# Adjacency stage of a graph network: degree sums on four column tiles, and cutoff scaling of the edge gates on ScalarE

## The chip, the cores and the metric

The kernel runs on one core of one Trainium2 chip. The metric is the device time of one execution in microseconds (us), lower is better; the time before is the median of three runs.

## The reference, cut to what matters

A graph of 3125 nodes (48 features each) and 53125 edges goes through four message-passing layers. The stage at issue prepares two things that later layers use. The first is the adjacency matrix A, where A[s, d] counts the edges from s to d, and its column sums, the in-degrees (with one more for the loop that `gcn_conv` adds):

```python
deg = jax.ops.segment_sum(jnp.ones_like(d, dtype=h.dtype), d, num_segments=n)
dinv = jnp.where(deg > 0, jax.lax.rsqrt(deg), 0.0)
norm = dinv[s] * dinv[d]
```

The second is the gate of the last layer: a small network on 40 attributes of each edge, multiplied by a cutoff weight `cw` that depends on the edge alone.

```python
gate = jax.nn.silu(edge_attr @ W1.T + b1) @ W2.T + b2
cw = jnp.where(distances < CUTOFF, 0.5 * (jnp.cos(jnp.pi * distances / CUTOFF) + 1.0), 0.0)
msg = gate * h[dst] * (cw * mj)[:, None]
```

## The kernel before, in words

The code is written in Bass, engine by engine, with semaphores set by hand; each engine runs its instructions in program order. `adj` holds A in fp16: 128 partitions (source node modulo 128) by 25 tiles by 3136 destination columns.

**Windows.** The edges are sorted by destination, so a window of 16 destination columns gets its edges from 4 chunks of 128 edges. There are 196 windows. For each, VectorE (DVE) builds one-hot matrices: four TENSOR_SCALAR compares fill `mov`, the moving side (L709, one per chunk), and one TENSOR_TENSOR fills `sta`, the stationary side (L710). TensorE (PE) multiplies them, four accumulating matmuls of 400 columns (`window`, L1514), and ScalarE (ACT) copies the PSUM bank into `adj` (`evac_window`, L1298). `mov`, `sta` and the PSUM banks are doubled: DVE may build window w only when PE has done window w-2 (`win_done`), and PE may start w only when the one-hots stand (`onehots_built`) and w-2 is copied out (`win_evac`). GpSimd (POOL) prepares the compare keys, one group of four windows ahead.

**Pairs.** The gates go in 52 pairs of 512-edge blocks, a pair for every four windows; 49 pairs run beside the windows, the last three behind them. For pair i, PE runs `gate_hidden` (L1520, fp32, 512 columns), windows 4i and 4i+1, `gate_product` (L1526, eight fp32 passes of 96 columns), windows 4i+2 and 4i+3. ACT applies silu (L1304) between hidden and product, then copies the four windows out. The product is eight blocks of 48 gates per partition. DVE multiplies it by the cutoff in one TENSOR_TENSOR of 384 elements (`gate_out`, L716), one pair late: the product of pair i-1 is handled between windows 4i+1 and 4i+2, into one of two buffers `gst`. SyncE (SP) then stores the buffer (L386) and, in the same program order, loads the edge attributes two pairs ahead (L382), so an even pair's load is queued behind the store of the odd pair before it.

**Degrees.** The columns of `adj` fall into 7 groups of 448. `sum_degrees` (L1543) has the ones of `ones16[:, 0:1]` as a one-column stationary operand and `adj[:, k, ...]` of 25 tiles k as moving operand, and adds all 25 into row 0 of PSUM bank 6. The 25 matmuls of group c are spread over the seven pairs after the group's windows, 3 or 4 behind each pair's last window; pairs 0 to 6 have none. The last group's 25 stand together behind pair 49. ACT copies each sum row to `degrow` (L1313, L1326), and 25 tiny matmuls (L1566) turn the row into a column. PE and ACT run pairs 7 to 48 as a hardware loop of three turns of 14 pairs, DVE loops over two pairs; pairs 0 to 6 are written out on PE and ACT.

Behind the windows DVE runs a layernorm (from L752), whose square root is ACT's (L1332), then checks the degree sum, and the graph layers begin. Those layers multiply by `adj`; one of them also uses matmuls with a 32-column stationary operand on four column tiles of the array (`third_group`, L1698), between matmuls on the full array (L1628).

Of the kernel before, what the change touches and what calls it, by code (L numbers as in the profile page):

```python
# [83 lines left out]
def build(nc, d, out):  # L84
    with ExitStack() as ctx:
# [104 lines left out]
        degrow = H[0:1, 4224:4224 + 6 * SCW]  # L190
        degrow_end = dinv_q[0:1, 400:400 + SCW // 2].bitcast(F16)
# [423 lines left out]
        def _(dve):  # L615
# [16 lines left out]
            v.tensor_scalar(ident16, iota16, pidx[:, 0:1], None, ALU.is_equal).then_inc(s["ident_ready"], 1)  # L632
            v.tensor_copy(iota_rep, bc(iota16.unsqueeze(2), [P, P, WCH]))
# [85 lines left out]
            def windows_and_gates(i, slot, turn=None):  # L719
# [3 lines left out]
                if turn is not None:  # L723
                    gate_out(i - 1, 1 - slot, turn)
                window_onehots(i * 4 + 2, slot, 2)
                window_onehots(i * 4 + 3, slot, 3)

            windows_and_gates(0, 0)
            windows_and_gates(1, 1, 0)
            windows_and_gates(2, 0, 0)  # L730
            with dve.Fori(1, NWIN // 8) as n:
                windows_and_gates(n * 2 + 1, 1, n)
                windows_and_gates(n * 2 + 2, 0, n)
            gate_out(NPAIR - 4, 0, NPAIR // 2 - 2)
# [545 lines left out]
        def _(act):  # L1280
# [25 lines left out]
            def four_windows(i, par):  # L1306
                gate_silu(i, par)
                for k in range(4):
                    evac_window(i * 4 + k, k % 2)

            def degree_row(c):
                act.wait_ge(s["deg_mm"], c + 0)
                a.activation(degrow[:, bass.ds((c - 1) * SCW, SCW)], ps[0:1, 6, 0:SCW], ACT.Copy).then_inc(s["deg_row"], 1)  # L1313
# [3 lines left out]
            for i in range(SC):  # L1317
                four_windows(i, i % 2)
            with act.Fori(0, SC // 2) as cc:
                for j in range(2 * SC):  # L1320
                    four_windows(cc * (2 * SC) + (SC + j), (SC + j) % 2)
                    if j % SC == SC - 1:
                        degree_row(cc * 2 + (1 + j // SC))
            gate_silu(NPAIR - 3, 1)
            act.wait_ge(s["deg_mm"], SC)
            a.activation(degrow_end, ps[0:1, 6, 0:SCW], ACT.Copy).then_inc(s["deg_row"], 1)  # L1326
# [150 lines left out]
        def _(pe):  # L1477
# [59 lines left out]
            def sum_degrees(c, ks):  # L1537
# [4 lines left out]
                for k in ks:  # L1542
                    ins = mm(ps[0:1, 6, 0:SCW], ones16[:, 0:1], adj[:, k, bass.ds(c * SCW, SCW)], start=(k == 0), stop=(k == NT - 1))  # L1543
# [3 lines left out]
            pe.wait_ge(s["ones_ready"], 1)  # L1547
# [3 lines left out]
            with pe.Fori(0, SC // 2) as cc:  # L1551
# [386 lines left out]
```

## Time and profile before

| | us |
|---|---|
| median of 3 runs | 1633.16 |
| lowest and highest | 1631.23, 1653.43 |
| the profiled execution, its own time | 1638.74 |
| its span, first to last instruction | 1636.9 |
| mean granted TensorE clock in it | 0.958 |

The durations all come from the profiled execution. In its rows a matmul's duration is that of a pipelined instruction: back to back, the next one starts about half way through, so costs on PE are read from start to start. For the other engines the duration nearly is the pitch. Idle time in front of a group is given with what ended it.

### The profile page before, as it was taken

To read this page: it belongs to the slowest core of one execution; us is meant where nothing else is said; L and a number is where in the kernel's file an instruction comes from. 1 tells how busy PE (TensorE), PEld (TensorE's weight loads), DVE (VectorE), ACT (ScalarE), POOL (GpSimd) and SP (SyncE) were. 2 spreads that over 40 slices of the span, in tenths; PEclk is the share of its full clock that TensorE was granted. 3 is DMA by queue.
4 is the path that set the end of the run, shared out by engine and by line. 5 is a ranking of instruction groups with operands and counts; after the bars stand their busy time and mean duration, and the time that the engine had idled before them with its cause. 6 is when DMAs were issued, how large, how long until landed. Compare 5 with 4: busy or idle time off the path is not lost.

```text
span 1636.9 us, 30491 instructions
## 1 busy us (share of the span) xinstructions
PE 1410.6 (86%) x8976; PEld 901.3 (55%) x8976; DVE 1133.3 (69%) x3339; ACT 578.4 (35%) x960; POOL 945.4 (58%) x1273
## 2 busy tenths in 40 slices
PE   5899999989899899999999799569888888888874
PEld 3555555547566664477667777335444444444443
DVE  5899999975576576462524724469888878888877
ACT  0444444431312120110110832146555555555550
POOL 1222222277876677777776600477777777777760
PEclk9999999989999999997999889779999999999997
DMA  4211211120022511110000000373333333333340
GB/s 109 64 60 56 62 53 61 62 43 3 10 66 77 165 36 33 49 32 2 4 2 3 2 24 1 65 92 99 87 88 88 88 88 86 86 87 85 87 98 15
DMA packets 122146, 94.93 MB, mean 58 GB/s; under 512 B 54150, under 2 KB 110115, under 8 KB 121955
## 3 DMA queue, kind: packets, MB, share of 16 engines
q1 hardware_dynamic: 92818, 69.36, 15.2%
q0 software_dynamic: 27648, 24.55, 7.7%
q8 instruction: 46, 0.75, 0.2%
q10 hardware_dynamic: 1608, 0.06, 0.1%
q14 instruction: 26, 0.21, 0.0%
HBM read 72.76 MB, written 21.13 MB: 57 GB/s over the span
## 4 chain that ended last, share of the span: by engine, by line
PE 41%; POOL 24%; DVE 16%; issue 10%; DMA 3%; ACT 3%; POOLq 2%; ACTq 0%; DVEq 0%
POOL adj L610 23%; PE ps L1628 17%; DVE H L709 5%; PE ps L1514 3%; PE ps L1816 2%; PE ps L1520 2%; PE ps L1653 2%; PE ps L1543 2%; PE ps L1749 2%; DVE H L710 2%; DMA adj<-hv_nodes,H 2%; PE ps L1733 2%; ACT adj L1430 2%; POOLq L554 1%; PE ps L1686 1%
## 5 line engine op out<-in xcount | busy, mean ns | idle before, releaser
L587 POOL DMA_INDIRECT zst<-in_node_type,zix x416 | 422.5, 1016 | 160.4 <-issue 132.5
L1837 PE MATMUL ps<-adj 128*128 128x392 f16 x2496 | 437.5, 333 | 84.8 <-DVE adj L1207 84.7
L610 POOL DMA_INDIRECT adj<-hv_nodes,H x416 | 409.6, 985 | 130.8 <-issue 125.6
L1837 PEld LDWEIGHTS ps<-adj 128*128 128x128 f16 x2496 | 237.9, 99 | 256.0 <-DVE adj L1207 86.2
L1628 PE MATMUL ps<-adj,H 128*96 128x384 f16 (+3 forms) x1800 | 312.1, 332 | 4.5 <-ACT H L1355 4.5
L1628 PEld LDWEIGHTS ps<-adj,H 128*96 128x96 f16 (+1 forms) x1800 | 199.1, 113 | 105.4 <-issue 11.6
L709 DVE TENSOR_SCALAR H<-dinv_q,big 128x400 f16<-128x400 f16 x784 | 199.7, 314 | 27.5 <-PE ps L1514 27.4
L1514 PE MATMUL ps<-H 128*128 128x400 f16 x784 | 163.0, 340 | 21.3 <-DVE H L710 19.7
L556 POOL COPY big<-big 128x12 f32 x196 | 31.7, 201 | 225.6 <-DVE H L710 186.0
L1514 PEld LDWEIGHTS ps<-H 128*128 128x128 f16 x784 | 81.5, 117 | 105.8 <-issue 60.8
L1298 ACT ACTIVATE adj<-ps 128x400 f32 (+1 forms) x196 | 98.7, 504 | 113.8 <-PE ps L1514 110.2
L1201 DVE TENSOR_SCALAR adj<-adj,H 128x784 f16<-128x784 f16 x312 | 130.6, 421 | 0.0
L1207 DVE TENSOR_TENSOR adj<-adj 128x384 f16<-128x384 f16 x416 | 123.8, 359 | 0.9 <-ACT adj L1455 0.9
L1449 ACT ACTIVATE adj<-adj 128x192 f16<-128x192 f32 x104 | 37.7, 363 | 241.1 <-DVE adj L1237 241.1
L1222 DVE TENSOR_TENSOR adj<-ps,adj 128x256 f32<-128x256 f32 x104 | 44.1, 424 | 107.6 <-DMA adj<-hv_nodes,H 102.2
L1365 ACT ACTIVATE S<-ps 96x768 f32<-96x768 f32 (+3 forms) x24 | 19.7, 821 | 222.3 <-PE ps L1628 184.7
L1441 ACT ACTIVATE adj<-adj,H 128x784 f16<-128x784 f16 x104 | 97.0, 932 | 0.9 <-POOL adj L601 0.9
L1455 ACT ACTIVATE adj<-adj 128x768 f16<-128x768 f16 x104 | 87.6, 842 | 18.8 <-DVE adj L1242 15.0
L1445 ACT ACTIVATE adj<-adj 128x784 f16<-128x784 f16 x104 | 87.4, 840 | 0.0
L902 DVE TENSOR_REDUCE rtot<-adj 128x1 f32<-128x3136 f16 x25 | 84.5, 3408 | 0.3 <-DVE big L1072 0.2
L710 DVE TENSOR_TENSOR H<-S,big 128x512 f16<-128x512 f16 x196 | 81.6, 416 | 0.0
L1606 PE MATMUL ps<-adj 128*128 128x512 f16 x259 | 68.8, 410 | 2.8 <-DVE S L716 2.1
(344 smaller groups left out, 1809.7 us busy)
## 6 DMA issues: line engine op xcount, KB each, us to landing
adj<-type_src_rows SPq DMA_DIRECT2D x104, 119.0 KB
adj<-gate_edges SPq DMA_DIRECT2D x104, 96.0 KB
S<-in_edge_attr SPq DMA_DIRECT2D x104, 80.0 KB
zst<-in_node_type,zix POOLq DMA_INDIRECT x416
adj<-hv_nodes,H POOLq DMA_INDIRECT x416
gate_edges<-big SPq DMA_DIRECT2D x26, 192.0 KB, 2.1
gate_edges<-S SPq DMA_DIRECT2D x26, 192.0 KB, 2.0
relu<-big SPq DMA_DIRECT2D x6, 648.0 KB
```

Source lines behind the costliest of these rows:

```text
L587: g.indirect_dma_start(out=zst[:, j % 2, k:k + 1], out_offset=None, in_=d["node_type"][:, None], in_offset=bass.IndirectOffsetOnAxis(ap=zi ...
L610: g.indirect_dma_start(out=lh[:, b % LB, k, :], out_offset=None, in_=HV_d, in_offset=bass.IndirectOffsetOnAxis(ap=ldst[:, c:c + 1], axis=0 ...
L709: v.tensor_scalar(mov[:, par, k, :], iota_w, key[:, slot, j, k:k + 1], None, ALU.is_equal)
L710: v.tensor_tensor(sta[:, par, :, :], iota_rep, bc(lok[:, slot, j, :].unsqueeze(1), [P, P, WCH]), ALU.is_equal).then_inc(s["onehots_built"], 1)
L1201: return v.tensor_scalar(ohn[:, par, k, :], iota_b, lsrc[:, bass.ds(b * 4 + k, 1)], None, ALU.is_equal)
L1207: ins = v.tensor_tensor(mst[:, par, k, :, :].rearrange("p m (a z) -> p m a z", z=2), bc(hl2[:, par, k, :, :].unsqueeze(2), [P, C2P, SA // ...
L1298: a.activation(adj[:, :, bass.ds(w * WIN, WIN)], ps[:, par, 0:NT * WIN].rearrange("p (s x) -> p s x", x=WIN), ACT.Copy).then_inc(s["win_ev ...
L1441: a.activation(ohn[:, par, 3, :], iota_b, ACT.Abs, scale=-1.0, bias=lsrc[:, bass.ds(b * 4 + 3, 1)]).then_inc(s["l_apart"], 1)
L1455: a.activation(hl2[:, par, :, :, :], bc(hl[:, par, :, :].unsqueeze(3), [P, 4, C2P, 2]), ACT.Copy).then_inc(s["l_twin"], 1)
L1514: ins = mm(ps[:, par, 0:NT * WIN], sta[:, par, :, k], mov[:, par, k, :], start=(k == 0), stop=(k == WCH - 1))
L1628: ins = mm(ps[0:m1 - m0, bank + c, 0:hw], lhs, adj[:, t, QCOL[q] + c * hw:QCOL[q] + (c + 1) * hw], start=(t == 0), stop=(t == NT - 1))
L1837: ins = mm(ps[:, 2 * g_ + c, 0:SH], mst[:, par, k, 2 * FW * g_:2 * FW * (g_ + 1), :].rearrange("p m a -> p (m a)"), ohn[:, par, k, c * SH: ...
```

## The change

Two edits in the adjacency stage, and one that goes with them.

1. **Degree sums.** The stationary operand becomes `one_first`, 128 by 32, with ones in its first column and zeros elsewhere (one more DVE instruction in the preamble). Matmul k writes PSUM partitions 32(k mod 4) to 32(k mod 4)+31, so four matmuls in a row are on four different column tiles. The four partial sums stand in rows 0, 32, 64 and 96 of bank 6, the other rows are zero. ACT's copy now takes 128 partitions, and the turning matmuls contract over 128 partitions with the ones column, which adds the four up.
2. **Cutoff scaling.** `gate_out` for pairs 0 to 48 goes from DVE to ACT: eight ACTIVATE copies of 48 columns from PSUM, each with its own `scale=cw[:, ...]` column, two behind each window copy. DVE's `gate_out` stays for the last three pairs. DVE now waits for ACT's 49th `gate_out` before the layernorm.
3. **PE's loop is unrolled.** Pairs 7 to 48 become straight-line code on PE, with constant addresses and waits; ACT and DVE keep loops.

```diff
-        degrow = H[0:1, 4224:4224 + 6 * SCW]
+        degrow = H[:, 4224:4224 + 6 * SCW]
+        one_first = dinv_q[:, 208:224].bitcast(F16)
...
+            v.tensor_scalar(one_first, iota16[:, 0:32], 0.0, None, ALU.is_equal).then_inc(s["ones_ready"], 1)
...
-                if turn is not None:
-                    gate_out(i - 1, 1 - slot, turn)
                 window_onehots(i * 4 + 2, slot, 2)
...
-            gate_out(NPAIR - 4, 0, NPAIR // 2 - 2)
+            four_windows(0, 0)
+            with dve.Fori(0, NWIN // 8) as n:
+                four_windows(n * 2 + 1, 1)
+                four_windows(n * 2 + 2, 0)
+            dve.wait_ge(s["g_evac"], NPAIR - 1)
...
+            def gate_out(g, par, turn, j0=0, j1=8):
+                if j0 == 0:
+                    act.wait_ge(s["gate_done"], g + 3)
+                    if not (isinstance(turn, int) and turn == 0):
+                        act.wait_ge(s[f"gstored{par}"], turn * 16)
+                for j in range(j0, j1):
+                    ins = a.activation(gst[par][:, C * j:C * j + C], ps[:, 4 + par, 2 * C * (j % 4) + C * (j // 4):2 * C * (j % 4) + C * (j // 4) + C],
+                                       ACT.Copy, scale=cw[:, bass.ds(g * 8 + j, 1)])
+                if j1 == 8:
+                    ins.then_inc(s["g_evac"], 1)
...
                 for k in range(4):
                     evac_window(i * 4 + k, k % 2)
+                    if turn is not None:
+                        gate_out(i - 1, 1 - par, turn, 2 * k, 2 * k + 2)
...
-                a.activation(degrow[:, bass.ds((c - 1) * SCW, SCW)], ps[0:1, 6, 0:SCW], ACT.Copy).then_inc(s["deg_row"], 1)
+                a.activation(degrow[:, bass.ds((c - 1) * SCW, SCW)], ps[:, 6, 0:SCW], ACT.Copy).then_inc(s["deg_row"], 1)
...
+            gate_out(NPAIR - 4, 0, NPAIR // 2 - 2)
             gate_silu(NPAIR - 3, 1)
...
-                    ins = mm(ps[0:1, 6, 0:SCW], ones16[:, 0:1], adj[:, k, bass.ds(c * SCW, SCW)], start=(k == 0), stop=(k == NT - 1))
+                    j = 32 * (k % 4)
+                    ins = mm(ps[j:j + 32, 6, 0:SCW], one_first, adj[:, k, c * SCW:(c + 1) * SCW], start=(k < 4), stop=(k >= NT - 4))
...
-            with pe.Fori(0, SC // 2) as cc:
+            for cc in range(SC // 2):
...
-                ins = mm(ps[0:wd, 7, t:t + 1], row, ones16[0:1, 0:1], start=True, stop=True)
+                ins = mm(ps[0:wd, 7, t:t + 1], row, ones16[:, 0:1], start=True, stop=True)
```

On PE, behind a pair's last window, the program before has one degree matmul after another, each with a register instruction (ISA) for its address. L1514 is a window, L1520 the next pair's hidden layer.

```order
L1511 REGISTER_ALU
L1512 REGISTER_ALU
L1514 MATMUL ps<-H 128x400 x4
L1543 ISA
L1543 MATMUL ps<-adj,dinv_q 1x448
L1543 ISA
L1543 MATMUL ps<-adj,dinv_q 1x448
L1543 ISA
L1543 MATMUL ps<-adj,dinv_q 1x448
L1518 ISA
L1520 MATMUL ps<-S,wreg 128x512
```

In the changed program the same place has no register instruction; its lines are L1526 for a window, L1556 for the degrees and L1532 for the hidden layer.

```order
L1526 MATMUL ps<-H 128x400 x8
L1538 MATMUL ps<-wreg,S 128x96 x4
L1526 MATMUL ps<-H 128x400 x8
L1556 MATMUL ps<-adj,dinv_q 32x448 x4
L1532 MATMUL ps<-S,wreg 128x512
```

The number of degree matmuls and their place are the same; their output is 32 rows in place of one, and the register work is gone from PE.

On ACT, in its loop, a pair before is one silu (L1304) and four window copies (L1298).

```order
L1304 ACTIVATE S<-ps,wreg 112x512
L1297 ISA
L1298 ISA
L1298 ACTIVATE adj<-ps 128x25x16
L1297 REGISTER_ALU
L1298 ISA
L1298 ACTIVATE adj<-ps 128x25x16
```

After the change the silu is L1302, a window copy L1296 and a piece of the cutoff scaling L1310, which writes one of the two `gst` buffers (in `S` or in `big`).

```order
L1302 ACTIVATE S<-ps,wreg 112x512
L1295 ISA
L1296 ISA
L1296 ACTIVATE adj<-ps 128x25x16
L1306 REGISTER_ALU
L1310 ISA
L1310 ACTIVATE S<-ps,big 128x48
L1310 ISA
L1310 ACTIVATE S<-ps,big 128x48
L1295 REGISTER_ALU
L1296 ISA
L1296 ACTIVATE adj<-ps 128x25x16
```

Behind each window copy stand two scaling copies, each with a register instruction of its own, so the next window's copy is queued behind them.

## Rows read from the trace of the kernel before

**Rows 1.** The page: busy tenths of 40 slices (41 us each), and a group with its mean ns.
```profile
PE   5899999989899899999999799569888888888874
...
DVE  5899999975576576462524724469888878888877
ACT  0444444431312120110110832146555555555550
...
L1628 PE MATMUL ps<-adj,H 128*96 128x384 f16 (+3 forms) x1800 | 312.1, 332 | 4.5 <-ACT H L1355 4.5
```

**Rows 2.** Instructions of L1520 alone (two per pair), in two stretches: us, busy (count).
```profile
47.70:81.10 33.40, 6.59 (x12) 2.29 (x13) 1.00 0.22 66
87.50:335.30 247.80, 45.01 (x80) 11.89 (x80) 1.00 0.19 59
```

**Rows 3.** PE's timeline, 149 to 162 us: start, us, line, out<-in, count [idle before].
```profile
154.21 0.87 PE L1514 MATMUL ps<-H 128*128 128x400 f16 x4 [0.40 <-DVE H L710]
155.01 0.73 PE L1543 MATMUL ps<-adj,dinv_q 128*1 x3
155.67 1.13 PE L1520 MATMUL ps<-S,wreg 80*128 80x512 f32 x2
156.63 1.52 PE L1514 MATMUL ps<-H 128*128 128x400 f16 x8
...
161.07 0.92 PE L1543 MATMUL ps<-adj,dinv_q 128*1 x4
```

**Rows 4.** DVE's timeline of the same pair.
```profile
151.38 1.08 DVE L709 TENSOR_SCALAR H<-dinv_q,big 128x400 f16<-128x400 f16 x4 [0.61 <-PE ps L1514]
...
153.67 0.41 DVE L710 TENSOR_TENSOR H<-S,big 128x512 f16<-128x512 f16 x1
...
157.51 0.79 DVE L709 TENSOR_SCALAR H<-dinv_q,big 128x400 f16<-128x400 f16 x3 [0.42 <-PE ps L1514]
```

**Rows 5.** Timeline in pairs 0 to 6, which have no degree matmuls.
```profile
61.06 1.01 DVE L709 TENSOR_SCALAR H<-dinv_q,big 128x400 f16<-128x400 f16 x4
...
62.33 1.01 DVE L709 TENSOR_SCALAR H<-dinv_q,big 128x400 f16<-128x400 f16 x4
...
63.27 0.44 DVE L710 TENSOR_TENSOR H<-S,big 128x512 f16<-128x512 f16 x1
...
63.76 0.87 PE L1514 MATMUL ps<-H 128*128 128x400 f16 x4 [0.43 <-DVE H L710]
...
64.47 1.02 PE L1520 MATMUL ps<-S,wreg 80*128 80x512 f32 x2
...
65.33 1.84 PE L1514 MATMUL ps<-H 128*128 128x400 f16 x8
```

**Rows 6.** PE's timeline, 455 to 462 us: into and out of four column tiles.
```profile
454.80 1.46 PE L1628 MATMUL ps<-adj,H 128*128 128x384 f16 x8
456.19 4.25 PE L1698 MATMUL ps<-adj,H 128*32 128x384 f16 x100
460.37 1.80 PE L1628 MATMUL ps<-adj,H 128*128 128x384 f16 x10
```

**Rows 7.** ACT's groups by form: busy us, mean ns of one | idle before.
```profile
L1298 ACT ACTIVATE adj<-ps 128x400 f32 x168 | 84.7, 504 | 95.7 <-PE ps L1514 92.1
L1304 ACT ACTIVATE S<-ps,wreg 112x512 f32<-112x512 f32 x52 | 35.8, 688 | 53.2 <-PE ps L1520 53.2
...
L1332 ACT ACTIVATE sq<-sq 128x48 f32<-128x48 f32 x1 | 0.2, 243 | 10.3 <-DVEq L868 10.3
```

**Rows 8.** Timeline behind the last window.
```profile
341.04 1.40 DVE L752 TENSOR_REDUCE stat<-X 128x25 f32<-128x1200 f32 x1 [0.63 <-PE ps L1514]
...
344.67 4.89 PE L1543 MATMUL ps<-adj,dinv_q 128*1 128x448 f16 x25
...
347.23 0.40 DVE L740 COPY sq<-stat 128x25 f32<-128x25 f32 x1
...
351.44 0.23 ACT L1332 ACTIVATE sq<-sq 128x25 f32<-128x25 f32 x1
```

More of the change, by code:

```diff
@@ L188, in build @@
         c0f = Hf[0:1, 3200:3200 + NWIN]
-        degrow = H[0:1, 4224:4224 + 6 * SCW]
-        degrow_end = dinv_q[0:1, 400:400 + SCW // 2].bitcast(F16)
+        degrow = H[:, 4224:4224 + 6 * SCW]
+        degrow_end = dinv_q[:, 400:400 + SCW // 2].bitcast(F16)
+        one_first = dinv_q[:, 208:224].bitcast(F16)
         all_keys = Hf[:, 2400:2400 + NCHUNK]
@@ L717, in gate_out, with four_windows @@
                                 bc(cw[:, bass.ds(g * 8, 8)].rearrange("p (o k) -> p k o", o=2).unsqueeze(3), [P, 4, 2, C]), ALU.mult).then_inc(s["g_evac"], 1)
-            def windows_and_gates(i, slot, turn=None):
+            def four_windows(i, slot):
                 dve.wait_ge(s["key_ready"], i + 1)
@@ L722, in windows_and_gates @@
                 window_onehots(i * 4 + 1, slot, 1)
-                if turn is not None:
-                    gate_out(i - 1, 1 - slot, turn)
                 window_onehots(i * 4 + 2, slot, 2)
                 window_onehots(i * 4 + 3, slot, 3)
[L728 to L733, printed above, removed]
-            gate_out(NPAIR - 4, 0, NPAIR // 2 - 2)
+            four_windows(0, 0)
[3 more added lines that the diff above has]
+            dve.wait_ge(s["g_evac"], NPAIR - 1)
             nsq = [0]
@@ L1304, in gate_silu, with four_windows @@
                 a.activation(silu[0:ZB + C, par, :], ps[0:ZB + C, 2 + par, :], ACT.Silu, bias=b1c).then_inc(s["silu_done"], 1)
-            def four_windows(i, par):
+            def gate_out(g, par, turn, j0=0, j1=8):
[8 more added lines that the diff above has]
+                    ins.then_inc(s["g_evac"], 1)
+            def four_windows(i, par, turn=None):
                 gate_silu(i, par)
@@ L1317, in _ @@
             for i in range(SC):
-                four_windows(i, i % 2)
+                four_windows(i, i % 2, (i - 1) // 2 if i else None)
             with act.Fori(0, SC // 2) as cc:
                 for j in range(2 * SC):
-                    four_windows(cc * (2 * SC) + (SC + j), (SC + j) % 2)
+                    four_windows(cc * (2 * SC) + (SC + j), (SC + j) % 2, cc * SC + (SC + j - 1) // 2)
                     if j % SC == SC - 1:
                         degree_row(cc * 2 + (1 + j // SC))
+            gate_out(NPAIR - 4, 0, NPAIR // 2 - 2)
             gate_silu(NPAIR - 3, 1)
             act.wait_ge(s["deg_mm"], SC)
-            a.activation(degrow_end, ps[0:1, 6, 0:SCW], ACT.Copy).then_inc(s["deg_row"], 1)
+            a.activation(degrow_end, ps[:, 6, 0:SCW], ACT.Copy).then_inc(s["deg_row"], 1)
             nsq = [0]
@@ L1542, in sum_degrees @@
                 for k in ks:
-                    ins = mm(ps[0:1, 6, 0:SCW], ones16[:, 0:1], adj[:, k, bass.ds(c * SCW, SCW)], start=(k == 0), stop=(k == NT - 1))
+                    j = 32 * (k % 4)
+                    ins = mm(ps[j:j + 32, 6, 0:SCW], one_first, adj[:, k, c * SCW:(c + 1) * SCW], start=(k < 4), stop=(k >= NT - 4))
                 if NT - 1 in ks:
                     ins.then_inc(s["deg_mm"], 1)
-            pe.wait_ge(s["ones_ready"], 1)
+            pe.wait_ge(s["ones_ready"], 2)
             pe.wait_ge(s["in_gate"], 16 * len(gate_small))
```

## The prediction

> **What bounds the kernel now.** I read the page's busy tenths first. The adjacency stage fills slices 1 to 8: there PE and DVE are both at 8 to 9 tenths and ACT at 4 [rows 1]. Two engines so near to full that neither is full say that they wait for each other in a ring, so the next view is the timeline of one pair, PE's beside DVE's. Before it, the period: counting L1520, two instructions per pair, gives 40 pairs in 247.8 us, 6.19 us each, where there are degree matmuls, and 6 pairs in 33.4 us, 5.57 us each, in the first seven pairs, where there are none [rows 2].
>
> The ring of one pair, in start times [rows 3, 4]. DVE starts the one-hots of the pair's third window at 151.38, after 0.61 us of idle that PE ended, and ends those of the fourth at 154.08 (153.67 + 0.41): 2.70 us. PE starts the fourth window at 154.21 (0.13 later), the degree matmuls at 155.01 (0.80), the next hidden layer at 155.67 (0.66 for three), the next first window at 156.63 (0.96). When that is done DVE may build the next third window, at 157.51 (0.88). Sum 6.13 us, for a pair with three degree matmuls; with four it is 0.19 more. DVE's own work in a pair is only four windows and a `gate_out`, and it idles 0.4 to 0.6 us right behind the `gate_out`. So `gate_out` is not in the ring there; the degree matmuls are.
>
> In the first seven pairs it is the other way round: no idle stands before DVE's third window at 61.06 [rows 5], and 5.57 is DVE's own work. A window costs it 1.27 us (62.33 less 61.06), four of them 5.1, and the rest of the 5.57, 0.49 us, is the `gate_out`.
>
> **The degree sums.** A pair has 25/7 = 3.57 of them. Per pair they take now: fourth window to degrees 0.80 against 0.71 from the fourth window straight to the hidden layer (64.47 less 63.76) [rows 3, 5], so 0.09 to get in; 3.57 x 0.188 = 0.67 for the matmuls (0.92 for four at 161.07 less 0.73 for three at 155.01 is 0.19 each); and 0.09 to get out (0.66 less 3 x 0.188). In all 0.86 us.
>
> What four column tiles do stands in this trace. L1698 has 100 such matmuls of 384 columns: they start at 456.19 and the full array is back at 460.37, so 4.18 us, 42 ns each, where the L1628 of the same length behind them have 0.163 each (ten in 1.80 us, the last counted whole at 0.33: 1.47/9) [rows 1, 6]. Four go for one. Getting in costs 0.09 (454.80 + 8 x 0.163 = 456.10, next start 456.19), getting out 0.12 (4.18 less 25 x 0.163). A pair's 3 or 4 degree matmuls are always on different tiles, since k runs on. So a pair's degrees become 0.09 + 0.19 + 0.12 = 0.40 us, 0.46 less. Times 42 pairs: **19.3 us**. Bounds: nothing, if they do not overlap, and 0.86 per pair (36 us), if they vanished.
>
> The Trainium skill says in "TensorEngine Tiling (Array Packing)", § Key Properties, that changing the tiling mode drains TensorE. By that rule each pair would pay the drain twice, which speaks against short visits such as these. This trace agrees that a switch costs, but only 0.09 and 0.12 us, and the one-column tile of before already pays 0.09 each way. If a drain were the difference between a matmul's 0.33 us and its pitch of 0.16, 0.17 us each way, the saving would be 0.13 us per pair smaller, 14 us in place of 19 [rows 1].
>
> **PE unrolled.** In the loop PE wakes 0.13 us after DVE's last one-hot (154.08 to 154.21) [rows 3, 4]; in the straight-line pairs 0.05 (63.27 + 0.44 = 63.71, to 63.76) [rows 5]. This hop is once in the ring: 0.08 x 42 = **3.4 us**. Fetching three times as much PE code I cost at nothing: the matmul pitch of 0.163 us in the straight-line graph layers [rows 6] is denser in instructions than this stage. Bounds: 0, and a loss of a few us if the fetch stalls now and then.
>
> The new ring is 2.70 + 0.05 + 0.71 + 0.40 + 0.96 + 0.88 = 5.70; less the 0.05 by which the sum of before overshoots its mean (6.13 + 0.57 x 0.19 = 6.24 against 6.19) it is about **5.65 us** per pair.
>
> **`gate_out` off DVE.** In the 42 pairs it buys nothing by itself, since DVE idles behind it; but the ring gets 0.54 shorter, and that would use up the 0.4 to 0.6 us that DVE idles now [rows 4]; with the 0.49 of the `gate_out` gone DVE is at 5.1 and stays clear of the ring's 5.65. In the first seven pairs DVE's 5.57 falls to 5.1, but PE's ring without degrees, 2.65 + 0.05 + 0.71 + 0.86 + 0.88 = 5.15 [rows 5, 4], then is the longer. I take 5.20, with a little for hand-overs: 7 x 0.37 = **2.6 us**.
>
> **`gate_out` on ACT.** The trace has no small copy from PSUM with a scale column. The nearest row is 128x48 fp32 at 243 ns, from SBUF; the far end is the 400-column window copy, 504 ns; below, nothing can be less than 0, and 0.1 us is as low as I would believe [rows 7]. I take 0.24 per copy. ACT's pair is then 0.69 for silu, four window copies at 0.6 with their wake-up, and 8 x 0.24 = 1.9: 5.0 us, plus 0.07 for the degree row (a 448-column copy, some 0.5 us, in every seventh pair), against a period of 5.65. What is queued behind the new copies: the next window's copy, which PE needs two windows later, and the next silu, which the product needs. The hidden layer's two instructions last 1.13 us [rows 3]; before silu can start, the fourth window's copy and two scaling copies fit in about that time, and the product comes only behind two more windows. So it is hidden, with some 0.3 us in hand. The other dependant is SP: it stores a pair, then loads attributes. The store now goes out at the pair's end rather than in the middle, half a period later, and the load that it holds back is wanted a whole pair after that; I cost it at nothing and keep a rival for it.
>
> **The tail.** The last group's 25 degree matmuls take 4.89 us now [rows 8] and would take about 1.5. But DVE's layernorm, which started at 341.04, now waits for ACT's last `gate_out`, eight copies behind the last window and a degree row, until about 344.5. Its way to the square root is 6.6 us (341.04 to 347.63), so that falls at about 351.2, where it stands at 351.44 now, held up by the 25 degree matmuls, ACT's copy of them and a table load. One wait takes the other's place: **0**, from -1 to +1.
>
> **The sum.** 19.3 + 3.4 + 2.6 + 0 = 25.3 us. Against the profiled execution's 1638.7 (a span of 1636.9 and 1.8 around it) that is 1613.4. The median of the runs is 5.6 lower, 1633.2, and everything behind the stage only moves forward, so the forecast is **1608 us**, 1.5% less. About 2% (33 us, down to 1600.5) is what a measurement of this kernel can tell from no change.
>
> **Rivals.**
> - *ACT becomes the bound* (the slower side). Everything hangs on the new copy's price a, start to start: ACT's pair is 3.2 + 8a. It passes the 5.65 ring at a = 0.31 and is slower than before (49 pairs, 299 us in all) at a = 0.36; at 0.50, the price of the 400-column copy, the stage takes 49 x 7.2 = 353 us, **1687 us**. For it: each copy carries a register instruction and a scale pointer. Against it: 48 elements is little beside the 400 of the copy at 0.50 us, and the nearest row is 0.24 [rows 7]. Chance 0.07.
> - *ACT gives part of it back*, a between 0.31 and 0.36, say 0.34: 49 x 5.9 = 289 us in place of 299, **1623 us**. Chance 0.13. The Trainium skill's "ScalarE: Activation LUTs", § Rules for kernel authors, budgets about 0.3 us per ACTIVATE with a pointer operand and 0.83 ns per element, which for 48 columns is 0.34 us as an estimate. No row here has this form; the rule's own number would make ACT the bound, and this rival's time is its result.
> - *The column tiles do not overlap here*, because two visits a pair are too short or the same adj is read: only the hop and the first pairs are left, 6 us, **1627 us**. Rows 6 speak against it. Chance 0.05.
> - *Both terms count*: if the `gate_out` on DVE in truth delays the ring, the period falls to DVE's 5.1. Then it is 42 x 1.09 + 7 x 0.44 = 49 us, **1584 us**; with PE a little behind, 5.3, it is 39 and **1594 us**. For it: DVE and PE are the ring's two halves. Against it: the idle of 0.61 ended by PE stands behind the `gate_out`. Chance 0.12.
> - *The shifted store or PE's code fetch stalls PE* by some tenths per pair: **1620 us**. Chance 0.05.
>
> **How the numbers follow.** Forecast 0.58, the rivals 0.07, 0.13, 0.05, 0.12 and 0.05. The range runs from 1596, which takes part of the case where both count, to 1628, which holds ACT giving part back. Faster by over 2% needs 33 us: most of "both terms count" and the lower edge of the forecast, 0.17. Slower by over 2%: ACT at a above 0.45, 0.05. The rest, 0.78, is within 2%.
>
> **What would show it.** Right: L1520's successor comes every 5.6 to 5.7 us; three or four degree matmuls start within 20 ns of each other, and 0.40 us lies between fourth window's end and hidden layer; DVE idles about 0.5 us per pair before its third window; the small ACT copies are at 0.2 to 0.3 us. Wrong: PE waits for ACT at the product or at a window; DVE without idle at 5.1 per pair; the degree matmuls one behind another.

## The result, and the profile after

| | before | after |
|---|---|---|
| median, us (20 runs each) | 1643.88 | 1627.95 |
| lowest to highest | 1631.23 to 1660.95 | 1615.81 to 1637.06 |
| ratio after / before, 95% interval | | 0.9903 [0.9878, 0.9929] |
| the profiled execution, its span | 1636.9 | 1613.8 |
| first matmul of the graph layers (end of the stage) | 367.1 | 348.9 |
| span behind it | 1269.8 | 1264.9 |

The change gains 16 us, 12 to 20 by the interval, where 25 were forecast. Two things about the base have to be said first. The 1633.16 of three runs, from which the forecast of 1608 was counted, lay low: 20 runs of the same kernel have a median of 1643.88. And the profiled execution of after is the fastest of its 20. Its span is 23.1 us shorter, but only 18.2 of that lie before the graph layers, which the change does not touch; what lies behind differs from run to run with the granted clock (1263.9 us in the profiled execution of e7 below, mean clock 0.960, and 1288.3 in that of e10, 0.942). So the stage is the sharper measure, and it is what the experiments are compared by: 367.1 less 348.9 is **18.2 us**, inside the 12 to 20 of the medians.

The page of after, its tenths. ACT has risen from 4 to 6 or 7 in slices 2 to 8, and PE and DVE both stay at 8 or 9 as in [rows 1]; the stage ends in slice 9.

```profile
PE   5899898979999899999998899469888888888874
...
DVE  5899898974668477353434714469888888888877
ACT  0777676731222020110110922046555555555551
```

The period, by the two hidden-layer instructions (now L1532) of each pair, as in [rows 2]: us, PE busy (count), PEld (PE's weight loads) busy (count), granted clock, DMA share, GB/s. First pairs 1 to 6, then three stretches of 13 pairs each.

```profile
46.47:79.34 32.87, 6.85 (x12) 2.31 (x13) 0.98 0.17 56
...
85.45:158.93 73.48, 14.63 (x26) 3.87 (x26) 1.00 0.20 63
167.58:240.98 73.40, 14.63 (x26) 3.87 (x26) 1.00 0.21 63
249.61:323.20 73.59, 14.63 (x26) 3.87 (x26) 1.00 0.21 63
```

13 pairs in 73.48 us are 5.65 us each, the forecast ring. But between the stretches stands one pair each that they leave out:

```profile
158.90:167.55 8.65, 1.12 (x2) 0.30 (x2) 0.80 0.22 65
240.95:249.60 8.65, 1.12 (x2) 0.30 (x2) 0.80 0.22 63
```

They cost 3.0 us more than their neighbours, each. Over the 41 pairs that gives 237.75 us, 5.80 on average, against 254.20 before.

One ordinary pair of after, timeline, to be laid beside [rows 3, 4]: start, us, engine and line, count, idle before.

```profile
146.44 1.01 DVE L711 TENSOR_SCALAR H<-dinv_q,big 128x400 f16<-128x400 f16 x4
...
146.57 0.87 PE L1526 MATMUL ps<-H 128*128 128x400 f16 x4 [0.42 <-DVE H L712]
...
147.37 0.37 PE L1556 MATMUL ps<-adj,dinv_q 128*32 128x448 f16 x3
147.37 0.41 DVE L712 TENSOR_TENSOR H<-S,big 128x512 f16<-128x512 f16 x1
...
147.66 1.13 PE L1532 MATMUL ps<-S,wreg 80*128 80x512 f32 x2
...
148.63 1.52 PE L1526 MATMUL ps<-H 128*128 128x400 f16 x8
...
149.51 1.02 DVE L711 TENSOR_SCALAR H<-dinv_q,big 128x400 f16<-128x400 f16 x4 [0.46 <-PE ps L1526]
```

The ring is there step by step: fourth window to degrees 0.80, three degree matmuls and back to the hidden layer 0.29 (0.66 before), then 0.97 and 0.88. DVE idles 0.46 before its third window and PE ended it, as the forecast had it (0.5). ACT's groups beside them, by form, over pairs 8 to 48, for [rows 7]:

```profile
L1296 ACT ACTIVATE adj<-ps 128x400 f32 x164 | 82.9, 506 | 48.4 <-PE ps L1526 45.0
L1310 ACT ACTIVATE S<-ps,big 128x48 f32<-128x48 f32 x166 | 40.9, 305 | 0.0
...
L1302 ACT ACTIVATE S<-ps,wreg 112x512 f32<-112x512 f32 x41 | 28.2, 689 | 18.4 <-PE ps L1532 13.7 <-issue 4.7
```

A small copy lasts 0.305 us, but that is not its price: the group's 166 take 40.9 us, and two in a row stand in the timeline with 0.49 to 0.51 us, so the next starts 0.18 to 0.2 behind the first. Eight stand with 1.66 us, (1.66 - 0.30)/7 = 0.19. (So duration is not nearly the pitch for these copies, as the text under the first table has it for all engines but PE.) ACT waits for PE 45 us in these 41 pairs ahead of its window copies; it is no bound. The one odd entry is in the last row: 4.7 us of silu's idle ended by "issue", which is no engine. That is the two long pairs.

**A long pair.** The timeline at ACT's first loop turn:

```profile
159.62 0.55 ACT L1324 ACTIVATE H<-ps 128x448 f32 x1
...
162.53 0.69 ACT L1302 ACTIVATE S<-ps,wreg 112x512 f32<-112x512 f32 x1 [2.35 <-issue]
...
163.27 1.35 PE L1538 MATMUL ps<-wreg,S 113*128 113x96 f32 x8 [1.83 <-ACT S L1302]
...
164.41 2.88 PE L1526 MATMUL ps<-H 128*128 128x400 f16 x8
...
165.99 1.02 DVE L711 TENSOR_SCALAR H<-dinv_q,big 128x400 f16<-128x400 f16 x4 [2.54 <-PE ps L1526]
```

Read from the top: ACT has copied the degree row and next should apply silu, whose input is there by then (the hidden layer of 158.96 ends at 160.08). It starts 2.35 us behind the copy and waited for nothing that the profile names. PE's product waits for silu, 1.83 us. Behind that idle PE's granted clock is at the lower of its two levels, 1.2 GHz: eight window matmuls take 2.88 us where the ordinary pair has 1.52, which is the other half of the 3 us. PE in two stretches: us, busy (count), granted clock, DMA share, GB/s.

```profile
159.00:163.20 4.20, 2.44 (x14) 1.00 0.30 92
164.40:167.30 2.90, 2.90 (x13) 0.50 0.19 54
```

The DMA view of 159 to 163 us has two packets of 8 KB in an instruction queue; the same view at ACT's turn in the kernel before (168 to 172 us) has none, and there the next instruction starts 0.27 us behind the branch, not 2.7.

```profile
q14 instruction: 2, 0.02, 1.2%
```

The same queue in after from one turn to the next (160 to 242 us), and in the kernel before from one turn to the next (169 to 255 us) no instruction packet at all:

```profile
q14 instruction: 6, 0.05, 0.2%
```

**The first seven pairs** fell from 5.57 to 5.48 us (32.87 in pairs 1 to 6), not to 5.20. DVE's groups over them name the reason, and the timelines of DVE and GpSimd show it:

```profile
L711 DVE TENSOR_SCALAR H<-dinv_q,big 128x400 f16<-128x400 f16 x93 | 23.8, 321 | 2.6 <-POOL big L567 1.8 <-PE ps L1526 0.8
...
56.92 0.22 POOL L567 TENSOR_TENSOR big<-big 128x16 f32<-128x16 f32 x1
59.64 1.03 POOL L557 COPY big<-big 128x12 f32 x4 [2.50 <-DVE H L712]
...
57.29 1.02 DVE L711 TENSOR_SCALAR H<-dinv_q,big 128x400 f16<-128x400 f16 x4 [0.52 <-POOL big L567]
```

DVE waits for GpSimd's compare keys. The 2.50 us of idle ahead of GpSimd's copies is put down to DVE's L712, but that had ended at 56.77, before GpSimd itself was done (57.14). By the trace's register records, GpSimd loads four registers in this gap (L555, 0.63 us each with their range checks), which are not counted as busy. GpSimd's row of busy tenths looked idle (2 or 3), and it was nearly full.

**The tail**, for [rows 8]:

```profile
324.38 1.66 ACT L1310 ACTIVATE big<-ps,big 128x48 f32<-128x48 f32 x8
...
326.07 1.40 DVE L750 TENSOR_REDUCE stat<-X 128x25 f32<-128x1200 f32 x1 [3.94 <-ACT big L1310]
...
327.73 2.69 PE L1556 MATMUL ps<-adj,dinv_q 128*32 128x448 f16 x25
...
332.70 0.23 ACT L1344 ACTIVATE sq<-sq 128x25 f32<-128x25 f32 x1 [0.40 <-DVE sq L738]
```

From the hidden layer of pair 49 (323.29) to the square root it is 9.41 us, before 9.73 (341.71 to 351.44). The 25 degree matmuls take 2.69 in place of 4.89, and the layernorm waits 3.94 for ACT's last scaling copies: one went for the other. To the graph layers it is 25.6 us, before 25.4.

**Where 18.2 us come from**: pairs 8 to 48 16.4 (254.20 less 237.75); pairs 1 to 7, the last of which has the first degrees, 0.9; the tail -0.3; and 1.2 because pair 1 started earlier (46.57 against 47.75, while pair 0 starts at 36.0 in both). The runs below start pair 1 anywhere from 46.7 to 47.9, with the scaling on ACT (e3 46.7, e8 47.9) as on DVE (e9 46.8, e7 47.8), so this is not counted as the change's.

### The profile page after: what moved, and what is told of

Its sections match the earlier page's. It is cut to its first block, busy times and chain, and to the rows that moved or that the text cites. A ratio compares the mean times of both kernels' runs of the same rounds, so it can differ in the third digit from the quotient of the medians.

```text
span 1613.8 us, 30718 instructions
## 1 busy us (share of the span) xinstructions
PE 1384.8 (86%) x8976; PEld 896.8 (56%) x8976; DVE 1109.1 (69%) x3291; ACT 647.4 (40%) x1352; POOL 941.4 (58%) x1273
## 3 DMA queue, kind: packets, MB, share of 16 engines
q10 hardware_dynamic: 1608, 0.06, 0.1%
## 4 chain that ended last, share of the span: by engine, by line
PE 42%; POOL 24%; DVE 15%; issue 10%; ACT 4%; DMA 3%; POOLq 1%; ACTq 0%; DVEq 0%
POOL adj L611 24%; PE ps L1641 17%; DVE H L711 5%; PE ps L1526 4%; PE ps L1532 3%; PE ps L1829 2%; PE ps L1666 2%; PE ps L1762 2%; PE ps L1746 2%; ACT adj L1442 2%; DVE H L712 2%; DMA adj<-hv_nodes,H 1%; PE ps L1699 1%; PE ps L1711 1%; DVE rtot L900 1%
## 5 line engine op out<-in xcount | busy, mean ns | idle before, releaser
L711 DVE TENSOR_SCALAR H<-dinv_q,big 128x400 f16<-128x400 f16 x784 | 200.4, 318 | 31.6 <-PE ps L1526 29.9
L1526 PE MATMUL ps<-H 128*128 128x400 f16 x784 | 165.0, 344 | 20.0 <-DVE H L712 18.9
L557 POOL COPY big<-big 128x12 f32 x196 | 36.1, 223 | 208.2 <-DVE H L712 158.6
L1526 PEld LDWEIGHTS ps<-H 128*128 128x128 f16 x784 | 82.4, 117 | 102.4 <-DVE H L712 45.1
L1296 ACT ACTIVATE adj<-ps 128x400 f32 (+1 forms) x196 | 98.9, 505 | 59.7 <-PE ps L1526 55.5
L712 DVE TENSOR_TENSOR H<-S,big 128x512 f16<-128x512 f16 x196 | 82.0, 419 | 0.0
L1410 ACT ACTIVATE big<-ps,bias 108x384 f32<-108x384 f32 (+3 forms) x48 | 27.6, 585 | 108.9 <-PE ps L1699 56.9
```

What stands on the lines that cost most here:

```text
L711: v.tensor_scalar(mov[:, par, k, :], iota_w, key[:, slot, j, k:k + 1], None, ALU.is_equal)
L712: v.tensor_tensor(sta[:, par, :, :], iota_rep, bc(lok[:, slot, j, :].unsqueeze(1), [P, P, WCH]), ALU.is_equal).then_inc(s["onehots_built"], 1)
L1296: a.activation(adj[:, :, bass.ds(w * WIN, WIN)], ps[:, par, 0:NT * WIN].rearrange("p (s x) -> p s x", x=WIN), ACT.Copy).then_inc(s["win_ev ...
L1526: ins = mm(ps[:, par, 0:NT * WIN], sta[:, par, :, k], mov[:, par, k, :], start=(k == 0), stop=(k == WCH - 1))
```

## The experiments

The theory to be tried: (1) the degree tiles with PE unrolled are the whole gain; (2) the two long pairs are ACT fetching its own loop again, since the scaling copies have doubled the loop's code; (3) the cutoff scaling on ACT buys nothing where it stands; (4) GpSimd's keys are a second bound right behind the ring. The rival of (2) is that ACT is simply too busy at the turn, that of (1) and (3) that DVE without the scaling shortened the ring.

All programs in one table; "41 pairs" is the same stretch as above, from the hidden layer of pair 8 to that of pair 49. Each stage end is from one profiled execution, each ratio from the timed runs.

| run | ratio to before, 95% | stage end | 41 pairs | per pair |
|---|---|---|---|---|
| before | | 367.1 | 254.20 | 6.20 |
| after | 0.9903 [0.9878, 0.9929] | 348.9 | 237.75 | 5.80 |
| e1: after, ACT straight-line | 0.9886 [0.9826, 0.9946] | 343.7 | 231.90 | 5.66 |
| e2: tiles, PE unrolled | 0.9861 [0.9809, 0.9913] | 340.6 | 232.00 | 5.66 |
| e3: scaling on ACT only | 1.0035 [0.9998, 1.0071] | 370.1 | 255.80 | 6.24 |
| e4: PE unrolled only | 0.9978 [0.9948, 1.0007] | 364.5 | 250.55 | 6.11 |
| e5: e2, degrees moved | 0.9831 [0.9782, 0.9881] | 342.8 | 232.30 | 5.67 |
| e6: e1, degrees moved | 0.9803 [0.9750, 0.9857] | 336.5 | 225.60 | 5.50 |
| e7: before, degrees moved | 0.9888 [0.9839, 0.9937] | 346.2 | 233.75 | 5.70 |
| e8: e6, register loads first | 0.9744 [0.9703, 0.9785] | 328.9 | 217.45 | 5.30 |
| e9: e5, register loads first | 0.9771 [0.9734, 0.9807] | 335.9 | 227.65 | 5.55 |
| e10: e1, register loads first | 0.9819 [0.9780, 0.9859] | 342.8 | 231.05 | 5.64 |
| e11: e8, one GpSimd cast left out | 0.9781 [0.9710, 0.9852] | 328.9 | 217.60 | 5.31 |

### e1: ACT straight-line

```diff
-            with act.Fori(0, SC // 2) as cc:
+            for cc in range(SC // 2):
```

> The changed kernel with ACT's loop unrolled too. Measure: the start of the first graph-layer matmul (end of the stage; 367.07 us before, 348.73 after) and the start-to-start times of the hidden layers. Theory A (the two pairs of 8.65 us are ACT's loop turn, its larger body being fetched again): no pair over 6 us, period 5.65 throughout, stage end 6 us earlier, about 342.7, total about 6 us under the changed kernel. Rival (the two long pairs come from a wait of the scaling copies, on a store or on the product): they stay, stage end 348.7.

The long pairs are gone: the longest is 5.9 us, 41 pairs take 231.90 where after has 237.75, 5.85 less and 3 us for each turn. At the same place silu follows the degree row without a gap:

```profile
159.11 0.55 ACT L1324 ACTIVATE H<-ps 128x448 f16<-128x448 f32 x1
159.71 0.69 ACT L1302 ACTIVATE S<-ps,wreg 112x512 f32<-112x512 f32 x1
```

ACT does the same work in the same order, so "too busy at the turn" falls: it was the turn. The stage ends 5.2 us earlier (6 expected; the tail is 1.1 longer). The ratio's interval is wide and does not tell e1 from after; the stage does.

### e2: the tiles without the scaling's move, and e3: the scaling's move alone

e2 is the changed kernel with DVE's and ACT's `gate_out` as before; e3 is the kernel before with `gate_out` on ACT, copied word for word from the changed one.

```diff
 e2, DVE
+                if turn is not None:
+                    gate_out(i - 1, 1 - slot, turn)
 e3, ACT
+                    if turn is not None:
+                        gate_out(i - 1, 1 - par, turn, 2 * k, 2 * k + 2)
```

> The degree tiles and PE unrolled, gate_out back on DVE. Theory A (the ring through PE sets the period, gate_out on DVE is beside it): period 5.65 as in the changed kernel, no long pairs, first pairs 5.57, and behind the windows the square root comes about 3 us earlier because DVE waits for nothing; stage end 367.1 - 42 x 0.547 - 3 = about 341, total some 7 us under the changed kernel. Rival (with a shorter ring DVE's gate_out is in the way): period 5.75 to 6.0, stage end 345 to 355.

> The kernel before with gate_out on ACT alone; one-column degrees, PE in its loop. Theory A: period 6.19 unchanged, two turns of ACT's loop each cost about 3 us (the code fetch of 2.7 us is longer than ACT's slack), first pairs 5.5 instead of 5.57; stage end about 371, total 4 us over the kernel before. Rival (the move of gate_out gives something): stage end under 367.

e2 ends the stage at 340.6, 8.3 us ahead of the whole change (the intervals of the two ratios overlap): in the stage the second edit costs more than it brings. e3 agrees from the other side, 370.1 against 367.1, though its ratio of 1.0035 is not told from 1. Its median pair is 6.24 as before, its pairs 1 to 6 have after's periods to 0.1 us (5.75, 5.13, 5.68, 5.42, 5.13, 5.67) with the same waits for GpSimd, and it has the late silu at the turn, with PE's loop still a loop, so that it isn't PE's code:

```profile
166.82 0.53 ACT L1322 ACTIVATE H<-ps 1x448 f32 x1
169.76 0.69 ACT L1300 ACTIVATE S<-ps,wreg 112x512 f32<-112x512 f32 x1 [2.41 <-issue]
```

Its long pairs are 7.0 and 7.1 us, 0.7 and 0.9 over the median, not the 3 that were expected. PE waits for this silu too, but its clock stays at 2.4 GHz, and its next eight window matmuls take the ordinary 1.52 us:

```profile
170.50 1.13 PE L1536 MATMUL ps<-wreg,S 113*128 113x96 f32 x8 [1.42 <-ACT S L1300]
171.47 1.52 PE L1524 MATMUL ps<-H 128*128 128x400 f16 x8
```

So that e3 ended near the expected 371 is in part luck: of its 3.0 us, 1.6 lie in the 41 pairs and 2.9 in the tail (28.2 against 25.4), where the layernorm waits for ACT, and 1.5 were gained ahead of pair 8.

The code is what e2 and e3 differ in: by the trace, ACT goes through 218 instructions per loop turn in the kernel before and through 457 in after and in e3. The gap of 2.7 to 2.8 us stands at both turns of the two kernels with 457, and in none of those with 218 (before, e2, e4, e5, e7 and e9: at most 0.27). The Trainium skill, "Advanced Engine Details and Errata", § ISA Cache, gives an engine other than TensorE 32 KB in two lines of 256 instructions. By that rule a body of 218 fits and stays, and one of 457, unless it begins within the first 55 instructions of a line (512 less 457), lies in three lines and has to be fetched again at the branch. The trace agrees as far as it shows: instruction packets behind the branch with the larger body alone; they are of 8 KB, half of such a line. Where the body lies in its lines the trace does not show. That two packets and 2.7 us stand at a turn is this case's number.

e2's tail tells what the wait for ACT costs. With the scaling on DVE the layernorm does not wait for ACT, and the tiles' gain shows (25 matmuls in 1.50 us, at full clock, square root 6.50 us behind pair 49's hidden layer, 319.36 to 325.86, against 9.41 in after):

```profile
319.24 1.40 DVE L754 TENSOR_REDUCE stat<-X 128x25 f32<-128x1200 f32 x1 [0.56 <-PE ps L1516]
...
322.33 1.50 PE L1546 MATMUL ps<-adj,dinv_q 128*32 128x448 f16 x25
...
325.86 0.23 ACT L1334 ACTIVATE sq<-sq 128x25 f32<-128x25 f32 x1
```

### e4: PE unrolled alone

```diff
-            with pe.Fori(0, SC // 2) as cc:
+            for cc in range(SC // 2):
```

> The kernel before with PE's loop unrolled and nothing else. Theory A (PE wakes 0.08 us sooner per pair): period 6.11, stage end 363.7, 3.4 us earlier. Rival (the wake-up is not in the ring, or code fetch takes it back): period 6.19, stage end 367 or later.

41 pairs take 250.55 in place of 254.20, 0.09 us per pair (forecast 0.08), and the stage ends 2.6 earlier. The timed runs do not tell it from no change. It is a small term and it is where the forecast put it. The tiles weren't tried with PE's loop kept; e2 less e4, 250.55 to 232.00, is the tiles alone: 0.45 us per pair, forecast 0.46.

### e5 to e7: the degrees at another place in the ring

If the ring is what bounds, the degree matmuls cost because PE makes them between its fourth window and the next first one, while DVE waits. Between the third and the fourth window PE itself waits for DVE, and they should be free.

```diff
                 window(i * 4 + 2, 0)
+                if between is not None:
+                    between()
                 window(i * 4 + 3, 1)
```

> e2 (tiles, PE unrolled, gate_out on DVE) with a pair's degree matmuls between its third and its fourth window, where PE waits 0.4 us for DVE, instead of behind the fourth. Theory A (the degrees cost only because they stand in the ring): the ring falls to about 5.2 and DVE's own 5.57 is the period; stage end 340.6 - 42 x 0.08 = 337. Rival (the period is set by how much PE works in all): period stays 5.65, stage end 340.6.

> e1 (tiles, PE and ACT unrolled, gate_out on ACT) with the same move. Theory A: with the ring at 5.2 and DVE at 5.1 the next thing is GpSimd's key chain, which held DVE up in the first pairs at a mean of 5.4; period 5.4, DVE waiting for POOL, stage end about 343.7 - 42 x 0.24 = 334. Rival 1: no such bound, 5.15, stage end 323. Rival 2: PE work, 5.65, 343.7.

> The kernel before with the one-column degree matmuls moved between the third and the fourth window, nothing else (no tiles, PE loop kept, gate_out on DVE). Theory A: 0.86 us of degrees in 0.4 us of PE's idle delays the fourth window by some 0.3, and the ring is about 5.65 instead of 6.19: nearly all that the tiles gave; stage end about 345. Rival (PE's total work counts): period 6.19, stage end 367.

e7 is the plainest result of the study. No tiles, no unrolling, no scaling moved; the same one-column matmuls, each as dear as ever (four in 0.92), stand one window earlier, and the stage ends at 346.2, **20.9 us** earlier than before (22 expected) and ahead of the whole change (whose ratio the timed runs do not tell from this one's):

```profile
152.97 0.86 PE L1514 MATMUL ps<-H 128*128 128x400 f16 x4
...
153.76 0.92 PE L1545 MATMUL ps<-adj,dinv_q 128*1 x4
...
154.61 0.87 PE L1514 MATMUL ps<-H 128*128 128x400 f16 x4
```

DVE's idle behind PE is 21.7 us over the 41 pairs of before and nearly all gone here (2.9 in all); 5.70 is close to DVE's own 5.57. The two rows, before and e7:

```profile
L709 DVE TENSOR_SCALAR H<-dinv_q,big 128x400 f16<-128x400 f16 x649 | 165.6, 314 | 21.7 <-PE ps L1514 21.7
L709 DVE TENSOR_SCALAR H<-dinv_q,big 128x400 f16<-128x400 f16 x652 | 166.3, 316 | 2.9 <-POOL big L566 0.2
```

So the gain of the degree tiles was not in PE's busy time but in the 0.46 us of a ring.

e5 missed its expectation of 337. Its median pair is 5.57, DVE's own work with the scaling, as expected, but many take 5.85 and the mean is 5.67, since DVE waits for GpSimd's keys:

```profile
L711 DVE TENSOR_SCALAR H<-dinv_q,big 128x400 f16<-128x400 f16 x655 | 166.4, 314 | 3.2 <-POOL big L567 3.2
```

So 41 pairs took 232.30, no less than e2 and only 1.45 less than e7: once the ring is shorter than DVE's own work, the tiles bring next to nothing beyond it. e6, with the scaling on ACT, went below, to 5.50 (5.4 expected): here the moved scaling is worth something for the first time. Its period is neither the ring's nor DVE's 5.1. What holds it stands in DVE's groups for the 41 pairs of e6:

```profile
L711 DVE TENSOR_SCALAR H<-dinv_q,big 128x400 f16<-128x400 f16 x656 | 167.3, 318 | 13.0 <-POOL big L567 10.9 <-PE ps L1526 1.9
```

### e8 to e10: GpSimd's register loads ahead of its wait

```diff
-                pool.wait_ge(s["onehots_built"], n * 4 + 1)
                 c0 = [pool.value_load(c0i[0:1, bass.ds(n * 4 + j, 1)], min_val=0, max_val=NCHUNK - WCH) for j in range(4)]
+                pool.wait_ge(s["onehots_built"], n * 4 + 1)
```

> This is e6 (tiles between third and fourth window, PE and ACT straight-line, cutoff scaling on ACT) with GpSimd's four register loads of a key group placed ahead of its wait for VectorE instead of behind it. Theory: in e6 the period of 5.50 us was GpSimd's key chain (wait, 2.8 us of register loads, then 2.4 us of copies and arithmetic); VectorE idled 10.7 us behind L567. With the loads ahead of the wait the chain behind it is about 2.6 us, VectorE's idle behind L567 is gone, and the period falls to VectorE's own 5.1 or to the ring of 5.25: 41 x 0.25 = 10 us, stage end at about 326 (e6: 336.5), ratio to e6 about 0.994. Rival 1: the bound was PE's ring all along and GpSimd only late with it: the period stays at 5.5, stage end at 336. Rival 2: SyncE's order (load of the attributes behind the store of the scaled gates) takes over: PE's hidden layer waits for the attribute DMA in more than the three pairs of e6, period 5.35 to 5.5.

> This is e5 (tiles between third and fourth window, PE straight-line, cutoff scaling still on VectorE) with the same GpSimd edit as e8. VectorE's own work with the cutoff scaling is 5.57 us per pair. Theory: VectorE's last idle (2.7 us behind L567 in e5) goes, period 5.57 in place of 5.665, stage end at about 339 (e5: 342.8). Against e8 that is the true price of the cutoff scaling on VectorE once the ring no longer covers it: about 0.3 to 0.45 us per pair, 13 to 20 us. Rival: with e8 not under 5.5, e8 and e9 are equal within 4 us, and moving the cutoff scaling is worth nothing in any arrangement.

> This is e1 (the changed kernel with ACT straight-line) with the same GpSimd edit, degrees left where the change has them. Theory: the ring through the degrees bounds pairs 7 to 48, so their period stays 5.65; only the first seven pairs, where VectorE waited for keys, fall from 5.4 to about 5.2, as the prediction had it: stage end at 342.2 (e1: 343.7), a time not told from e1's. Rival: GpSimd held the steady pairs too, and their period falls below 5.6 (stage end under 341).

e8 is, by the stage, the best of the study (with e11, whose result is not the graph's) and beats both kernels: 1601.51 us against 1645.67 of before on the same chip, ratio 0.9744, stage end 328.9. That is 7.6 us better than e6 (10 were expected), and DVE's wait for the keys fell from 10.9 to 4.1 us over the pairs:

```profile
L711 DVE TENSOR_SCALAR H<-dinv_q,big 128x400 f16<-128x400 f16 x649 | 165.5, 317 | 4.5 <-POOL big L567 4.1
```

e9 has it at 335.9, so the scaling on DVE costs 7.0 us of the stage once nothing covers it: 10.2 in the 41 pairs (227.65 less 217.45) and 2.2 ahead of them, less 4.3 of tail, which ACT's last copies lengthen in e8, and 1.0 of an earlier start. At 0.25 us per pair it is less than the 0.3 to 0.45, 13 to 20 us, that were expected; the pair of e9 itself came as expected (5.55, forecast 5.57). The tail is in the timelines: from pair 49's hidden layer to the layernorm it is 3.07 us in e8 (302.05 to 305.12, wait for ACT 3.84) and 0.26 in e9 (313.45 to 313.71). The ratios of e8 and e9 overlap; that they differ rests on the stage.

e10 came out as the theory had it. The six first pairs take 31.60 us, 5.27 each and five of them 5.13 to 5.20, with no wait for GpSimd left:

```profile
47.72:79.32 31.60, 6.84 (x12) 2.32 (x13) 1.00 0.18 58
...
L711 DVE TENSOR_SCALAR H<-dinv_q,big 128x400 f16<-128x400 f16 x96 | 24.5, 316 | 0.8 <-PE ps L1526 0.8
```

while the pairs with degrees stay at 5.64, the ring's. So the forecast's 5.20 for those pairs was the right size for DVE and PE; a third engine stood in the way. Against e1, from which e10 differs in this edit alone, pairs 1 to 6 gain 0.8 us (32.4 to 31.6).

### e11: what still bounds e8

```diff
+                if cast:
+                    g.tensor_copy(lok[:, slot, :, :], raw[:, slot, :, :, 2])
...
+                group_keys(i * 2 + 1, 1, False)
+                group_keys(i * 2 + 2, 0, False)
```

e11 is e8 without GpSimd's cast of the source columns (L562) from the second group of keys on, so its adjacency matrix is not the graph's; it shows times only.

> This is e8 with one GpSimd instruction per key group left out: the cast of the source columns to fp16 (L562) is made for the first group alone, so the source side of the later one-hots is wrong while every other instruction is unchanged. It takes about 0.33 us off GpSimd's work per group (0.26 us and its issue). Theory: in e8 GpSimd still had the longest work of all, about 5.3 us a group (2.4 us of register loads, 2.9 us of copies and arithmetic), and its period of 5.30 us is that: here the period falls to between VectorE's 5.1 and the ring's 5.25, VectorE's idle behind L567 (4.1 us in e8) goes to under 1 us, stage end at about 326 (e8: 328.9). Rival: e8 was already bound by the ring of PE and VectorE, or by the attribute loads: the period stays at 5.30 within 0.03.

Here the theory fell. The median pair did get shorter (5.19 us against 5.25), but the 41 together did not: 217.60 against 217.45. DVE's wait for the keys fell only to 3.2 us, and PE now waited twice for the edge attributes, up to 1.0 us (e6 had three such waits, e8 none). The view of PE's waits in e11:

```profile
PE ps L1528 <- DVE H L714: 3.8, 11, 0.4
PE ps L1534 <- DMA S<-in_edge_attr: 1.8, 2, 1.0
```

In e8 GpSimd's records add up to the period and leave no free time, 2.39 us in front of the four copies (95.6 in 40 groups) and 2.9 behind, and yet 0.3 us less of it did not help. What is shown is that e8 stands at 5.30 with DVE's own work at 5.13; whether the last 0.17 belong to the keys, the attribute loads behind SP's stores, or to both in turn, stays open.

## Why the prediction was right or wrong

**The bound, right.** It read the ring off one pair of [rows 3, 4], said that the degree matmuls are in it and the `gate_out` is not, and put the new ring at 5.65 us. It is 5.65 (13 pairs in 73.48), and e1 and e2 have it over all 41. The tiles' term was 0.46 per pair, measured 0.45 (e4 to e2); switching in and out cost what the graph layers had shown (0.80 against 0.71 to get in; 0.29 to 0.31 for three or four matmuls and out). The Trainium skill has a drain at a change of tiling mode ("TensorEngine Tiling (Array Packing)", § Key Properties); the trace agrees in that a switch costs about 0.1 us each way here, not the 0.17 that was weighed against it. Whether that time is a drain no run shows. The wake-up of 0.08 came as 0.09 (e4).

**`gate_out` off DVE "buys nothing by itself" in the 42 pairs: right**, and its rival "both terms count" wrong for this change: e1 and e2 take the same 232 us with it and without. e8 against e9 shows when it would count, after the degrees have left the ring.

**`gate_out` on ACT: the mechanism right, one step missing.** ACT is not the bound; the copy's price was taken at 0.24, between ends of 0.1 and 0.50, and is 0.19 from start to start. The Trainium skill's budget ("ScalarE: Activation LUTs", § Rules for kernel authors), 0.34 us as an estimate for this form, is near the 0.305 that one copy lasts but well over what a row of them costs; its rival (ACT gives part back) fell. The step that failed is "So it is hidden": it holds for the copies' time and leaves out their code. This part counted ACT's work per pair and the engines queued behind it, and of code it priced only PE's, "fetching three times as much PE code I cost at nothing". The part of the change that made a hardware loop's body longer was ACT's. Its two turns, put at nothing, cost 2 x 3.0 = **6 us**, half as the late silu and half as PE's lower clock behind the idle (the row with 2.88 us). e1 takes it away, e3 brings the late silu into the old kernel, where it costs 1.6 us for both turns. No rival had it. The order views before and after showed the body's growth; it was read as queue order and not as size.

**The first seven pairs: wrong by size.** "5.20, with a little for hand-overs: 7 x 0.37 = 2.6 us" came as 5.48, about 0.6 us over six pairs. The step took the period for the larger of DVE's and PE's work, in a stage where four engines take part. GpSimd's part was not looked at since it has few busy tenths; its four register loads, 2.5 us per pair, are not in the busy count. From pair 1's hidden layer to pair 8's the forecast has 2.8 us less than before (6 x 0.37 and 0.54), after has 0.9 less and e10 2.7: some 2 us fell short. Only 0.7 of them is the register loads' for certain (e1 to e10); the rest lies between after and e1, half of it in pairs 1 to 6, where both run the same instructions, and stays open. The same loads held back e5 and e6.

**The tail, right:** forecast 0, measured -0.3. Counted from pair 49's hidden layer, the layernorm starts 3.45 us later than before (forecast 344.5 less 341.04, 3.46) and the square root 0.3 earlier (forecast 0.2). The 25 degree matmuls took 2.69 us at the lower clock and not 1.5, but they were not what the square root waited for. What the forecast did not say is that the first edit alone makes the tail a gain: with the scaling left on DVE the square root comes 3.2 us earlier (9.73 to 6.50 in e2) and the graph layers 4.1 (25.4 to 21.3).

**The other rivals.** Tiles not overlapping: no (three or four take 0.37 us together, where one-column ones take 0.73 or 0.92). SP's shifted store or PE's code: no stall in after; a few waits for attributes in e6 and e11, where the mean pair is 5.5 us or less.

**The total.** 25.3 us were forecast. Take off the 6 of ACT's turns and the 2 of the first pairs, and 17.3 remain; the stage gave 18.2 with 1.2 of an early start, 17.0 without it, and the medians 16 [12, 20]. The absolute figure, 1608, was another 10.7 us too low since the median of three runs was (1633.2 against 1643.9). That 1627.95 still lies inside the stated range is luck: its upper end, 1628, was there for a slow copy on ACT, which did not come, and the time got there by the low base and the loop turns, which were not in the sum.

## What to carry to other kernels

In a ring of engines that wait for each other, an instruction costs by where it stands, not by how long it lasts: before making it cheaper, look for the place where its engine already waits. Moving the old degree matmuls by one window was worth as much as making them four times cheaper (e7), and a tuned instruction on a bound that is about to pass to another engine is worth next to nothing (e5). When work moves to an engine with a hardware loop, count the instructions of the loop body as well as its microseconds, and before believing that the next bound is far, add up register work on engines that look idle.

## What the runs showed of the hardware

- Between the branch of ACT's loop and the next instruction lie at most 0.27 us with 218 instructions in the body and 2.7 to 2.8 us with 457 (after, e3), in after with two 8 KB instruction packets in the trace at that time.
- The register loads of GpSimd (a value from SBUF with its range check) take 0.63 us each, four in a row 2.5 us, and appear in the page as idle time, put down to whatever engine was last waited for.
- GpSimd's small operations differ in length by what DVE does at that time: L561 (128x16) has a mean of 226 ns in after and 484 ns in e8. In after none of the 37 between 86 and 300 us stands beside DVE's L712; in e8 all 40 do, and 38 of them end 0.08 us behind it, as this one:

```profile
203.98 0.56 POOL L561 TENSOR_TENSOR big<-big 128x16 f32<-128x16 f32 x1 [0.27 <-POOL big L557]
204.04 0.42 DVE L712 TENSOR_TENSOR H<-S,big 128x512 f16<-128x512 f16 x1
```

  So GpSimd's instruction seems held until L712 is done, which gives back part of what e8 gained on GpSimd. It is read from the times alone; no run moves the one without the other.
- A lower clock behind a wait can cost as much as the wait: in after PE's idle of 1.83 us is followed by eight window matmuls in 2.88 us, not 1.52, at 1.2 GHz, and in the tail 2.25 us of idle by 25 degree matmuls in 2.69, not 1.50. In e3, behind 1.42 us of idle at the turn, and in e2's tail, where the product waits only 0.78 us, the clock stays at 2.4 GHz.
